# Mamba's pass end: the second tile's output groups scaled by ScalarE, mixed by GpSimd and added to the residual once

**Trace summary.** The page is one execution under the profiler, slowest core; times in us unless marked ns, Lnnn a source line. Parts: engine busy times, 40 slices in busy tenths (PEclk is TensorE's granted clock), DMA queues, the critical chain, the costliest instruction groups (busy, mean ns, idle before and its releaser), DMA issues. The chain is left out here.

```text
span 1144.8 us, 32233 instructions
## 1 busy us (share of the span) xinstructions
PE 1042.2 (91%) x11660; PEld 889.1 (78%) x11660; DVE 868.9 (76%) x2283; ACT 674.4 (59%) x1550; POOL 585.0 (51%) x712
## 2 busy tenths in 40 slices
PE   5699999999999999956999999898999999895797
PEld 4588888888888888846979788887978788784254
DVE  6667677667676777768889797987889798776775
ACT  5465555555555666645737466564747656561386
POOL 4866666666666777743544535353443534350400
PEclk9899999999999999978999999999999999997599
DMA  6111111211221221010000000000000000001001
GB/s 232 56 48 39 37 38 38 38 45 37 74 73 65 66 66 63 1 74 1 2 1 0 0 0 0 0 0 0 0 0 0 0 0 0 1 2 43 1 33 42
DMA packets 33248, 34.83 MB, mean 30 GB/s; under 512 B 14313, under 2 KB 22953, under 8 KB 32946
## 3 DMA queue, kind: packets, MB, share of 16 engines
q1 hardware_dynamic: 33202, 34.23, 9.8%
HBM read 31.07 MB, written 3.15 MB: 30 GB/s over the span
## 5 line engine op out<-in xcount | busy, mean ns | idle before, releaser
L1374 DVE SCALAR_TENSOR_TENSOR xc<-m_pC,conv_w,xc 128x248 f32<-128x248 f32 (+2 forms) x576 | 223.8, 459 | 25.3 <-ACT xc L1172 25.2
L684 ACT ACTIVATE prob<-a_pS,nmax 128x257 f32<-128x257 f32 x256 | 119.5, 473 | 176.3 <-DVE nmax L731 158.7
L1172 ACT ACTIVATE xc<-m_pC,conv_b,conv_w 128x256 f32<-128x256 f32 x192 | 98.0, 562 | 144.9 <-PE m_pC L1508 144.9
L1508 PE MATMUL m_pC<-m_xrTs,w_high 128*128 128x256 f32 x768 | 149.6, 298 | 18.9 <-DVE xc L1374 16.8
L1508 PEld LDWEIGHTS m_pC<-m_xrTs,w_high 128*128 128x128 f32 x768 | 114.7, 193 | 31.3 <-DVE xc L1374 21.6
L65 POOL TENSOR_TENSOR kT<-kT_in,kT 128x257 fp32r<-128x257 f32 x128 | 88.8, 694 | 70.2 <-ACT kT L672 69.8
L731 DVE TENSOR_REDUCE nmax<-a_pS 128x2 f32<-128x514 f32 x128 | 88.6, 692 | 38.9 <-PE a_pS L891 37.6
L65 POOL TENSOR_TENSOR ctxT<-ctxT_in,ctxT 128x512 fp32r<-128x512 f32 x64 | 76.0, 1188 | 73.9 <-DVE ctxT L60 73.9
L1128 POOL TENSOR_TENSOR sz<-xc,sz 128x512 f32<-128x512 f32 x64 | 83.9, 1311 | 52.6 <-DVE xc L1397 52.4
L865 PE MATMUL a_pX<-ctxT,wk 128*128 128x258 f32 x768 | 109.3, 292 | 0.0
L875 PE MATMUL a_pX<-wv,ctxT 128*128 128x256 f32 x768 | 106.7, 288 | 0.0
(11 more groups left out here) (234 smaller groups left out, 2331.0 us busy)
## 6 DMA issues: line engine op xcount, KB each, us to landing
ctx_rows<-in_ctx SPq DMA_DIRECT2D x64, 256.0 KB, 2.6
w_stage<-in_in_w SPq DMA_DIRECT2D x8, 388.0 KB, 3.2
x_all<-in_x SPq DMA_DIRECT2D x4, 512.0 KB, 5.3
w<-in_w SPq DMA_DIRECT2D x2, 1024.0 KB, 9.2
w_out<-in_out_w SPq DMA_DIRECT2D x4, 512.0 KB, 3.9
sz<-in_in_w SPq DMA_DIRECT2D x2, 1024.0 KB, 5.8
out<-f_y SPq DMA_DIRECT2D x16, 128.0 KB, 1.7
w1T_dram<-w1T SPq DMA_DIRECT2D x1, 512.0 KB, 2.6
```

The lines of the kernel that those rows point to most:

```text
L684: act.activation(prob[:, i, g, 0:S], pS[:, half, 0:S], ACT.Exp, bias=nmax[:, i, c, half:half + 1], accum_out=rsum[:, i, g:g + 1]).then_inc ...
L1172: act.activation(conv_out(j), pC[s % 2][:, i * W2:(i + 1) * W2], ACT.Identity, bias=conv_b[:, j:j + 1], scale=conv_w[:, j, TAPS - 1:TAPS]) ...
L1374: ins = stt(out, new, conv_w[:, j, TAPS - 1 - k:TAPS - k], out, ALU.mult, ALU.add)
L1508: ins = pe.matmul(pC[s % 2][:, i * W2:(i + 1) * W2], w[:, c, col:col + P].bitcast(F32R), xrTs[:, xp, c, :].bitcast(F32R), start=(n == 0 an ...
```

**Starting point.**

| | before |
|---|---|
| median of 3 runs | 1149.23 us (1147.18 to 1150.42) |
| the profiled execution | 1146.56 us, span 1144.8 us |
| TensorE (PE) busy | 1042.2 us, 91% of the span |
| VectorE (DVE) busy | 868.9 us, 76% |
| ScalarE (ACT) busy | 674.4 us, 59% |
| GpSimd (POOL) busy | 585.0 us, 51% |
| mean granted TensorE clock | 0.967 of full speed |
| one pass, 728.6 to 794.0 us | 65.4 us, with TensorE busy 61.32, VectorE 55.67, ScalarE 39.85, GpSimd 29.34 |

**Computes.**

```python
y = y + D[None, None, :, None] * xs
y = y.reshape(B_, S, D_INNER)                 # D_INNER = 2048
g = y * _silu(z)
gg = g.reshape(B_, S, G, GROUP_SIZE)          # G = 8 groups of 256
var = jnp.mean(jnp.square(gg), axis=-1, keepdims=True)
g = (gg * jax.lax.rsqrt(var + EPS)).reshape(B_, S, D_INNER) * gate_norm_w
out = jnp.einsum('bsd,de->bse', g, out_proj_w)
return residual + out
```

**Change tried.** ScalarE multiplies each output group of the second tile by its factor into one of two SBUF buffers (`scaled`). GpSimd adds the eight scaled groups up in `mixed`, at the end of its pass program, and VectorE adds `mixed` to the residual once, in the next pass. The first tile is accumulated as before. Two orders change with it: at the pass end TensorE computes the sums of squares ahead of the third convolution pair, and the last output product of the first tile after the transposed sums; and VectorE computes the next pass's norms and the statistics of the second tile later in the pass, with TensorE's transposes of them one step later. In the feed-forward phase a semaphore between VectorE's copy of the identity and TensorE goes (not shown).

```diff
--- before.py
+++ after.py
@@ -1021,6 +1021,8 @@
         causal2 = sb("causal2", [P, MP])
         sz = sb("sz", [P, CH, W2])
         wz_in = sz[:, :, :].rearrange("p (c j) n -> p c (j n)", c=DC)
+        scaled = sb("scaled", [P, 2, D])
+        mixed = sb("mixed", [P, D])
         gv = sb("gv", [P, 2, MG])
         gsd = sb("gsd", [P, 2, MG])
         gr = sb("gr", [P, 2, MG])
@@ -1051,7 +1053,9 @@
         (xrT_ps, dt_ps, m_ps, conv_ps, z_ps, g_ps, xt_ps, y_ps, ss_ps, ssT_ps, o_ps) = (
             sem(n) for n in ("xrT_ps", "dt_ps", "m_ps", "conv_ps", "z_ps", "g_ps", "xt_ps", "y_ps", "ss_ps",
                              "ssT_ps", "o_ps"))
-        scans = sem("scans")
+        scans, scaled_ok, added_ok = (sem(n) for n in ("scans", "scaled_ok", "added_ok"))
+        SCALED, ADDED = 5, 1
+        ADDS, ACCS = MG - 1, MG + 1
         FREE = 1
         ACC = 5
         NCP = CC // 2
@@ -1150,11 +1154,20 @@
                         gate(u, g)
                         if g == 3 and more:
                             tokens_low(u + 1)
+                    pool.wait_ge(scaled_ok, SCALED + MG * u + 2)
+                    pool.wait_ge(acc_ok, ACC + ACCS * u)
+                    pool.tensor_tensor(mixed[:], scaled[:, 0, :], scaled[:, 1, :], ALU.add).then_inc(added_ok, 1)
+                    for g in range(2, MG):
+                        pool.wait_ge(scaled_ok, SCALED + MG * u + g + 1)
+                        pool.wait_ge(added_ok, ADDED + ADDS * u + g - 1)
+                        pool.tensor_tensor(mixed[:], mixed[:], scaled[:, g % 2, :], ALU.add).then_inc(added_ok, 1)
+                pool.sem_inc(added_ok, ADDED)
                 passes(body)(pool)
 
             @block.scalar
             def _(act):
                 act.sem_inc(z_ok, FREE)
+                act.sem_inc(scaled_ok, SCALED)
 
                 def gate_weights(c):
                     act.wait_ge(in_wz[c], 16)
@@ -1223,6 +1236,14 @@
                 def gate_sqrt(u):
                     act.wait_ge(gv_ok, FREE + 2 * u + 2)
                     act.activation(gsd[:], gv[:], ACT.Sqrt).then_inc(gsd_ok, 1)
+
+                def scale_groups(u, i):
+
+                    act.wait_ge(o_ps, NS * (2 * u + 1) + i + 1)
+                    for g in (2 * i, 2 * i + 1):
+                        act.wait_ge(added_ok, ADDED + ADDS * u + (0 if g < 2 else max(1, g - 2)))
+                        act.activation(scaled[:, g % 2, :], pO[i][:, (g % 2) * D:(g % 2 + 1) * D], ACT.Copy,
+                                       scale=gr[:, 1, g:g + 1]).then_inc(scaled_ok, 1)
 
                 def body(u, more):
                     tap0(u, AHEAD)
@@ -1266,13 +1287,16 @@
                     if more:
                         dt_exp(u + 1)
                     square(u, 6)
-                    if more:
-                        tap0(u + 1, 2)
                     square(u, 7)
                     sums_copy(u)
+                    if more:
+                        tap0(u + 1, 2)
                     gate_sqrt(u)
                     if more:
                         tap0(u + 1, 3)
+                    act.wait_ge(gr_ok, u + 1)
+                    for i in range(NS):
+                        scale_groups(u, i)
                 gate_weights(0)
                 tokens_t(0)
                 tokens_high(0)
@@ -1407,20 +1431,25 @@
                     dve.reciprocal(gr[:], gsd[:]).then_inc(gr_ok, 1)
                     dve.wait_ge(gr_ok, u + 1)
 
-                def accumulate(u, q, i):
+                def accumulate(u, i):
+
+                    x = sh.x[:, ds(2 * u, 1), :].rearrange("p a d -> p (a d)")
+                    dve.wait_ge(o_ps, 2 * NS * u + i + 1)
+                    for g in (2 * i, 2 * i + 1):
+                        dve.wait_ge(acc_ok, ACC + ACCS * u + g)
+                        stt(x, pO[i][:, (g % 2) * D:(g % 2 + 1) * D], gr[:, 0, g:g + 1], x,
+                            ALU.mult, ALU.add).then_inc(acc_ok, 1)
+
+                def add_mixed(u):
+
+                    x = sh.x[:, ds(2 * u + 1, 1), :].rearrange("p a d -> p (a d)")
+                    dve.wait_ge(added_ok, ADDED + ADDS * (u + 1))
+                    tt(x, x, mixed[:], ALU.add).then_inc(acc_ok, 1)
+
+                def statistics(u, q):
 
                     n = 2 * u + q
-                    x = sh.x[:, ds(n, 1), :].rearrange("p a d -> p (a d)")
-                    dve.wait_ge(o_ps, NS * n + i + 1)
-                    for g in (2 * i, 2 * i + 1):
-                        dve.wait_ge(acc_ok, ACC + MG * n + g)
-                        stt(x, pO[i][:, (g % 2) * D:(g % 2 + 1) * D], gr[:, q, g:g + 1], x,
-                            ALU.mult, ALU.add).then_inc(acc_ok, 1)
-
-                def statistics(u, q):
-
-                    n = 2 * u + q
-                    dve.wait_ge(acc_ok, ACC + MG * (n + 1))
+                    dve.wait_ge(acc_ok, ACC + ACCS * u + MG + q)
                     dve.bn_stats(sh.stats[:, ds(n, 1), :].rearrange("p a n -> p (a n)"),
                                  sh.x[:, ds(n, 1), :].rearrange("p a d -> p (a d)")).then_inc(stats_ok, 1)
 
@@ -1429,19 +1458,21 @@
                     taps(u, AHEAD)
                     taps(u, AHEAD + 1)
                     if not (isinstance(u, int) and u == 0):
-                        for q in range(2):
-                            statistics(u - 1, q)
-                    if more:
-                        norms(u + 1)
+                        statistics(u - 1, 0)
                     taps(u, AHEAD + 2)
                     masked(u)
                     group_weights(u, 0)
                     taps(u, AHEAD + 3)
                     group_weights(u, 1)
+                    if not (isinstance(u, int) and u == 0):
+                        add_mixed(u - 1)
+                        statistics(u - 1, 1)
                     for k in range(4, MG):
                         taps(u, AHEAD + k)
                         skip_add(u, k - 4)
                         group_weights(u, k - 2)
+                        if k == 4 and more:
+                            norms(u + 1)
                     if more:
                         dt_raw(u + 1)
                     skip_add(u, 4)
@@ -1457,18 +1488,14 @@
                     if more:
                         dt_series(u + 1)
                     gate_norm(u)
-                    accumulate(u, 0, 0)
-                    accumulate(u, 0, 1)
-                    accumulate(u, 0, 2)
+                    accumulate(u, 0)
+                    accumulate(u, 1)
+                    accumulate(u, 2)
                     if more:
                         taps(u + 1, 2)
-                    accumulate(u, 0, 3)
-                    accumulate(u, 1, 0)
-                    accumulate(u, 1, 1)
+                    accumulate(u, 3)
                     if more:
                         taps(u + 1, 3)
-                    accumulate(u, 1, 2)
-                    accumulate(u, 1, 3)
                     if more:
                         own_.end()
                 def gate_weights_low(c):
@@ -1489,8 +1516,9 @@
                 with dve.Fori(1, NU - 1) as u:
                     body(u, True)
                 body(NU - 1, False)
-                for q in range(2):
-                    statistics(NU - 1, q)
+                statistics(NU - 1, 0)
+                add_mixed(NU - 1)
+                statistics(NU - 1, 1)
 
             @block.tensor
             def _(pe):
@@ -1524,7 +1552,7 @@
 
                 def decays(u, q):
                     pe.wait_ge(r_ok, 2 * (2 * u + q + 1))
-                    pe.wait_ge(acc_ok, ACC + 2 * MG * u - (0 if q else MG // 2))
+                    pe.wait_ge(scaled_ok, SCALED + MG * u - (0 if q else MG // 2))
                     for i in range(2):
                         for part in range(2):
                             ins = pe.matmul((pM if q else pX)[:, i * 512:(i + 1) * 512], sh.later_r[:, :].bitcast(F32R),
@@ -1603,7 +1631,7 @@
                 def out(u, q, i):
                     pe.wait_ge(gate_ok, MG * u + 2 * i + 2)
                     if q == 1:
-                        pe.wait_ge(acc_ok, ACC + 2 * MG * u + 2 * i + 2)
+                        pe.wait_ge(acc_ok, ACC + ACCS * u + 2 * i + 2)
                     elif i < 2:
                         pe.wait_ge(xt_ok, MG * u + MG - 1 + i)
                     else:
@@ -1648,7 +1676,7 @@
                     for k in range(4, MG):
                         conv(u, AHEAD + k)
                         x_t(u, k - 3)
-                        if k == 5 and more:
+                        if k == 6 and more:
                             head_t(u + 1)
                         if k == 7 and more:
                             head_dt(u + 1)
@@ -1669,13 +1697,13 @@
                     scan(u, 7)
                     out(u, 0, 1)
                     out(u, 0, 2)
+                    sums(u, more)
                     if more:
                         conv(u + 1, 2)
+                    sums_t(u)
```

(13 more changed lines are left out.)

**After the run.** New time over old: 1.0375, so slower.

| | before | changed |
|---|---|---|
| median | 1149.26 us (1147.18 to 1150.42, 4 runs) | 1191.38 us (1189.78 to 1196.06, 4 runs) |
| span of the profiled execution | 1144.8 us | 1189.0 us |

The changed kernel is slower: the ratio is 1.0375, with a 95% interval of 1.0342 to 1.0408. The forecast was 1162 us, between 1149 and 1172.

The account below looks back on a forecast made before the run. TensorE's order was taken to set the time at the boundary read, with GpSimd's new chain delaying it. Seven delays of 2.1 us, about 15 us, less about 2 us in the last pass, gave +13 us: 1162 us, 8 in 10 between 1149 and 1172.

Parts of the forecast that it names:

- The main cause: Pass end: GpSimd's seven additions stand ahead of the next pass's decay inputs, whose four multiplications take 7.52 us.
- The new timeline: Pass end read: GpSimd free near 790.6, its multiplications end near 798.2, second decay product 1.9 us later.
- The gain of 1.2 us for the earlier sums: Pass end: sums of squares ahead of the convolution start the second tile's first product about 1.2 us earlier, near 781.3.
- two scalings and one addition: After the last output product: scalings of 0.4 us each and the last addition of 0.7 us, before GpSimd is free.
- the last pass's gain of 2 us: Last pass's end: with no next pass to delay, it keeps about 2 us of gain.
- TensorE idle ahead of both decay products: Pass end: TensorE idles before both decay products; the second starts 1.9 us later than before.
- the group products start about 2.1 us later: Each of seven boundaries: ScalarE's exponential, tap and silus follow the later second decay product; seven times 2.1, about 15 us.
- The gain of 2.8 us: Pass end: second tile's products start about 1.2 us earlier, half of them take 3.62 not 5.42 us, ending 2.8 us earlier.
- too little slack: Rest of the pass: TensorE cannot win back the group products' delay of about 2.1 us.
- The other side of the forecast: Mixing ends early enough to hide decay inputs; each boundary keeps 2.8 us, near 1130 us; faster by over 0.3%: chance 0.18.

**Why the prediction was wrong.**

The forecast was 13 us more, 1162 us; the changed kernel took 1191.4 us in place of 1149.3, 42.1 us more.

**The main cause was named, and it is shown.** GpSimd's program held the next pass's decay inputs (four multiplications, 7.52 us) behind the seven additions that mix the scaled groups. GpSimd waited 11.6 us for the first scaled groups, and TensorE then waited 3.25 us for the inputs in each of seven pass ends. With the inputs made ahead of the additions, and nothing else moved, the changed kernel took 1152.1 us in place of 1191.4, and its seven pass ends 220.3 us in place of 256.4. These 36.1 us are the part of the 39.3 us that the moved block is shown to account for.

**The new timeline was forecast well.** The prediction put the start of the decay inputs 21.4 us, the second decay product 29.0 us and the group products some 36.4 us after the second output product of the first tile; 21.5, 29.2 and 36.5 us were measured. The gain of 1.2 us for the earlier sums was 1.25 us. Two details came out right in part by luck. Behind the last output product the prediction named two scalings and one addition, 1.5 us, but put GpSimd free 2.1 us behind it; 2.3 us was measured, because two additions, not one, were still to come (1.55 us together). And the last pass's gain of 2 us, for which no terms were given, was 1.9 us: 3.4 us from the new order (the kernel before with that order alone gained as much there) less 1.5 us that the mixing costs. The prediction also had TensorE idle ahead of both decay products: it was idle ahead of the first in all seven pass ends, and ahead of the second in three, by 1.2 us at most.

**The step that failed first: "the group products start about 2.1 us later".** It was 3.7 us. The size was off because of the pass that it was read against. In that pass end of the kernel before, the first half of the second tile's products took 5.42 us at a granted clock of 0.67. In the other six that have a pass after them they took 3.73 us, and the whole stretch was 32.6 to 32.8 us, not 34.35. So in six of seven pass ends the kernel before was 1.6 us better than taken, some 10 us together. The gain of 2.8 us that the prediction allowed for (1.2 us of order and 1.6 us of clock) was 1.25 us for the same reason: in six of seven pass ends there was no low clock to cure. In the one pass end that was read, the changed kernel took 36.47 us, 2.1 us more than 34.35, just as forecast; multiplying that by seven was the error. A look at the same line in a second pass would have shown it.

**The step that was left out: the group steps.** The prediction said that TensorE had too little slack there to win time back, and took them as unchanged. But the change also moved the norms of the next pass into them, and they grew from 32.45 to 34.20 us in each of six middle passes and by 0.9 us in the first, 11.4 us in all. With the norms put back alone the kernel took 1176.3 us. VectorE's total load had fallen; what the traces show instead is 3.8 us of it in a row, and TensorE waiting 0.22 us for the norms' result and 0.96 us for the product that VectorE made late behind them.

**The rest.** Seven pass ends (25.8 us together), the group steps (11.4 us) and the 1.9 us kept at the end make 25.8 + 11.4 - 1.9 = 35.3 us of the 44.2 us between the two profiles (42.1 us between the medians). The profiles differ by a further 5.4 us ahead of the first decay products and 3.5 us in the feed-forward phase. The kernel with only the new order has the feed-forward code of before and took the longer time in it too (96.8 us). From 30 to 40 us behind the first normalised tile the granted clock was 0.83 in the kernel before, 0.58 in the changed one and 0.55 in that one: it came back earlier in the kernel before, and why is not shown. The early part is short in some kernels (534.1 to 534.4 us) and long in others (538.8 to 539.5 us) that have the same program there, and most of that difference is there within the first 80 us: TensorE had made 437 products by then in the kernel before and 389 in the changed one, and at the 503 products of the next 40 us the missing 48 are an estimated 4 us. These 9 us of the profiles are not shown to be of the change, and their cause stays open.

**What was not separated.** The norms became slower in their new place (3.8 us from first start to last end, against 2.2 us in the kernel before), and they stand ahead of other work there. No run tells how the 1.75 us that a middle pass's group steps grew divides between the two.

**The other side of the forecast** was that the inputs would hide and each pass end keep its gain. In the kernel as changed they could not. With the inputs ahead of the additions and the norms in their old place it took 1141.0 us, faster than before; but the kernel before with the new order at the pass end alone took 1138.2 us, so that gain is the order's and not the mixing's.

**What to carry to other kernels.**

An engine with half its time idle still works through its program in order. What is appended to the end of an iteration stands ahead of the next iteration's first work, so ask when the appended work can start, not how long it takes: here 5.1 us of additions delayed 7.5 us of multiplications that had been ready 13 us before. Moving work off an engine that was not the limit gave nothing here (a pass of 64.0 us without and 63.9 us with it); the order of TensorE's work around a short wait gave 12 us. Read a duration that a forecast rests on in two or three iterations before it goes into a sum.

**What the runs showed of the hardware that was not expected.**

**VectorE's instructions grow longer beside GpSimd's.** The norms' 128x256 `TENSOR_SCALAR` takes 0.41 us as a median and up to 1.39 us in the changed kernel. In the pass shown, the long one began 0.09 us after a GpSimd multiplication of 1.33 us, and the 128x512 addition that began 0.04 us after a GpSimd one of 0.75 us took 1.26 us, not 0.69 us. The Trainium skill, "SBUF — State Buffer", section "SBUF: two separate sides", says that the two engines share a port pair by an exclusive lock, that the one that starts first holds it for its whole instruction, and that an instruction of VectorE with two SBUF inputs, or in a two-port mode, is blocked by it. The traces agree in part: each of the two ended only after GpSimd's instruction, but 0.15 and 0.54 us behind its end, sooner than the 0.41 and 0.69 us that a whole instruction behind a full block would take. GpSimd's two instructions kept their usual length (1.33 and 0.75 us, where the medians are 1.32 and 0.75 us). Whether this `TENSOR_SCALAR`, which reads one SBUF tensor, runs in a two-port mode the trace does not show. The taps, which read PSUM, took their usual 0.46 us each throughout.

**The clock.** A TensorE idle stretch of 2.2 us (1.91 in the first) was followed by a granted clock of 0.67 in one of the seven pass ends before another pass in the kernel before, and by products at their full-clock time of 3.73 us in the other six. At the last pass's end one of 2.44 us was followed by 0.67 over 5.2 us too; in the changed kernel the idle stretch there is 0.71 us, and the products take 3.70 us in place of 5.39 us:

```profile
1038.75 5.39 PE L1613 MATMUL m_pT<-w_out,sz 128*128 128x256 f32 x16 [2.44 <-DVE x_all L1417]
...
1079.65 3.70 PE L1641 MATMUL m_pT<-w_out,sz 128*128 128x256 f32 x16 [0.71 <-DVE x_all L1440]
```

In the changed kernel one of 3.25 us was followed by 0.60 over 3.8 us in the pass end shown, and the first decay product took from 1.19 to 2.07 us from pass end to pass end.

**ScalarE's table load.** The square root needs its function table loaded into ScalarE, which takes 1.28 us. Moved behind a tap, it left VectorE idle 2.03 us for the square root where it was 0.28 us before. The changed kernel, then the kernel before:

```profile
872.28 1.28 ACT L1238 ACT_TABLE_LOAD   x1
873.57 0.22 ACT L1238 ACTIVATE gsd<-gv 128x16 f32<-128x16 f32 x1
873.82 0.25 DVE L1431 RECIPROCAL gr<-gsd 128x16 f32<-128x16 f32 x1 [2.03 <-ACT gsd L1238]
...
845.66 1.28 ACT L1225 ACT_TABLE_LOAD   x1
...
847.60 0.25 DVE L1407 RECIPROCAL gr<-gsd 128x16 f32<-128x16 f32 x1 [0.28 <-ACT gsd L1225]
```

The Trainium skill, "ScalarE: Activation LUTs", section "What ACT_TABLE_LOAD costs", gives about 1283 ns for the load, and the trace agrees; it adds about 1380 ns of drain, for which the trace has no room: the load began at 872.28 and the square root at 873.57 us. Here the measurement decides: a switch cost 1.3 us.
